# First context block in row pieces, x's norm factor moved to the exponentials, last values in thirds, two plain units fewer

**Profile.** One profiled execution on the slowest core, in us unless ns is written; L12 is line 12 of the kernel. 1 busy time (PEld: TensorE's weight loads), 2 busy tenths in 40 slices (PEclk: granted clock), 3 DMA queues, 4 the chain that ended last, 5 costly groups with the idle time before them and its releaser, 6 DMA issues.

```text
span 158.0 us, 2461 instructions
## 1 busy us (share of the span) xinstructions
PE 151.4 (96%) x801; PEld 109.1 (69%) x803; DVE 99.7 (63%) x244; ACT 94.8 (60%) x218; POOL 73.1 (46%) x68
## 2 busy tenths in 40 slices
PE   6799999999989999999999999999999988999993
PEld 2468887455657677868797877778697764455992
DVE  0476869988568585877887889787843236114332
ACT  3074548917025776896968959595976110997320
POOL 2100000399713776597796969879697101000000
PEclk9999999999999999999999999999999999999999
DMA  5999999999999999999999999999999970000001
GB/s 126 345 400 335 222 223 220 222 223 220 223 223 222 224 224 221 224 223 226 231 231 233 229 231 240 252 259 233 270 259 185 289 177 0 4 0 0 0 0 66
DMA packets 66444, 31.35 MB, mean 198 GB/s; under 512 B 23040, under 2 KB 64256, under 8 KB 66432
## 3 DMA queue, kind: packets, MB, share of 16 engines
q1 hardware_dynamic: 66288, 30.94, 96.4%
q10 hardware_dynamic: 144, 0.26, 0.6%
HBM read 25.43 MB, written 0.26 MB: 163 GB/s over the span
## 4 chain that ended last, share of the span: by engine, by line
PE 83%; issue 7%; DMA 3%; DVE 2%; POOL 2%; ACT 1%; POOLq 0%
PE bank L445 12%; PE bank L461 8%; PE bank L463 8%; PE bank L462 8%; PE bank L599 8%; PE bank L397 8%; PE bank L492 7%; PE bank L541 5%; PE bank L558 4%; PE bank L377 3%; DMA x_sb<-in_x 3%; PE bank L501 2%; PE bank L622 2%; PE bank L620 2%; POOL wt_lo L352 2%
## 5 line engine op out<-in xcount | busy, mean ns | idle before, releaser
L352 POOL TENSOR_TENSOR wt_lo<-turned_split,wt_hi 128x512 fp32r<-128x512 f32 x56 | 70.4, 1285 | 43.8 <-ACT wt_hi L653 43.7
L653 ACT ACTIVATE wt_hi<-turned_split 128x512 fp32r<-128x512 f32 x56 | 33.5, 622 | 0.2 <-DVE turned_split L781 0.2
L781 DVE STREAM_TRANSPOSE turned_split<-raw 128x512 f32<-128x512 f32 x49 | 32.1, 683 | 0.0
L461 PE MATMUL bank<-wt_hi,xT_hi 128*128 128x512 f32 x42 | 21.7, 516 | 0.0
L722 ACT ACTIVATE p_sb<-p_sb,s_negmax 128x128 f32<-128x128 f32 x32 | 12.5, 391 | 8.8 <-DVE s_negmax L879 8.8
L463 PE MATMUL bank<-wt_hi,xT_lo 128*128 128x512 f32 x42 | 16.5, 394 | 0.0
L462 PE MATMUL bank<-wt_lo,xT_hi 128*128 128x512 f32 x42 | 16.5, 392 | 0.0
L445 PE MATMUL bank<-turned_whole,xT_full 128*128 128x512 f32 x32 | 16.1, 595 | 0.1
L781 DVE STREAM_TRANSPOSE turned_whole<-raw 128x512 f32<-128x512 f32 x19 | 12.8, 680 | 1.4 <-PE bank L445 1.3
L788 DVE TENSOR_TENSOR wt_lo<-bank,wt_hi 128x512 fp32r<-128x512 f32 x16 | 10.6, 686 | 4.3 <-ACT wt_hi L645 4.2
L645 ACT ACTIVATE wt_hi<-bank 128x512 fp32r<-128x512 f32 x16 | 9.1, 602 | 6.8 <-PE bank L377 6.8
(11 more groups left out here) (122 smaller groups left out, 287.8 us busy)
## 6 DMA issues: line engine op xcount, KB each, us to landing
raw<-in_L_attn_w_qkv SPq DMA_DIRECT2D x36, 256.0 KB, 6.7
raw<-in_L_attn_w_dense SPq DMA_DIRECT2D x32, 256.0 KB, 6.6
raw<-in_ctx SPq DMA_DIRECT2D x3, 1024.0 KB, 9.8
ffn_wt<-in_L_attn_w_qkv SPq DMA_DIRECT2D x12, 256.0 KB, 7.0
raw<-in_ctx SPq DMA_DIRECT2D x4, 256.0 KB, 4.3
x_sb<-in_x ACTq DMA_DIRECT2D x1, 256.0 KB, 4.1
out<-raw SPq DMA_DIRECT2D x2, 128.0 KB, 1.8
ffn_wt<-in_L_ffn_W_gate SPq DMA_TRANSPOSE x1, 11.4
```

What stands on the lines that cost most here:

```text
L352: nc.gpsimd.tensor_tensor(wt_lo[:, n_split[u] % WT_SLOTS, :], turned(u), wt_hi[:, n_split[u] % WT_SLOTS, :].bitcast(F32), ALU.subtract).th ...
L461: nc.tensor.matmul(dst[:], hi, w_hi, start=first, stop=False)
L653: nc.scalar.activation(wt_hi[:, n_split[u] % WT_SLOTS, :], turned(u), ACT.Copy).then_inc(turned_hi_ready, 1)
L781: nc.vector.transpose(turned(u).rearrange("p (j b) -> p j b", b=32), part).then_inc(unit_turned, 1)
```

**Timings so far.**

| what | value |
|---|---|
| time, median of 3 | 159.61 us (159.56 to 159.84) |
| the profiled execution's own time, its span | 159.86 us, 158.0 us |
| TensorE busy in the span | 151.4 us (96%) |
| VectorE, ScalarE, GpSimd busy | 99.7, 94.8, 73.1 us |
| GpSimd busy in 56 to 64, 64 to 72, 72 to 80 us | 5.24, 5.99, 6.12 of 8 us |
| granted TensorE clock | 1.00 throughout |
| transfers | 31.35 MB, queues busy from the start to about 130 us |
| x lands; row tiles 1 and 2 of the first context block land | 4.8; 5.4, 6.1 us |
| 256-column split matmuls of the last projection | 0.12 us apart |
| three FFN weight transfers issued; first FFN matmul | 103.6, 112.5, 119.8; 134.8 us |

**Computes.**

```python
def attn(q):                       # after projection: 32 query heads, 8 key and value heads of 128
    qkv = q @ w_qkv.T              # w_qkv 6144 x 512
    ...                            # causal softmax per head
    return attn @ w_dense.T        # w_dense 512 x 4096
x = x + softmax(layernorm(x) @ ctx.T) @ ctx
x = x + attn(layernorm(x))
x = x + (silu(h @ W_gate.T) * (h @ W_up.T)) @ W_down.T    # h = layernorm(x), W_gate 1792 x 512
```

**Change tried.** The transposes of the first context block go to units of 256 rows x 256 columns instead of 512 x 128, so that units 0 and 1 are filled by row tiles 0 and 1. Its products are done as 256-column matmuls, high parts first, low parts of x later. Six filler matmuls go. x is centred but no longer scaled before its transposes; its factor is applied as the scale of the exponentials and in the negated maximum. The last block's values are made in columns of 256, 128 and 128, with x1's statistics in quarters. Blocks k1 and v1 have one plain unit each instead of two.

```diff
-WARM_UP, WARM_FIRST, WARM_NORM, WARM_LAST = 7, 6, 6, 9
+WARM_UP, WARM_NORM, WARM_LAST = 7, 6, 9
...
-        return WHOLE_MOST if kind in "kv" else WHOLE_LEAST
+        return WHOLE_MOST if kind in "kv" and i == 0 else WHOLE_LEAST
...
-        x_early, x_late = bank[7], bank[3:5]
-        norm_bank = [[bank[7], bank[6]], [bank[5], bank[6]], [bank[5], bank[6]]]
+        x_early, x_late = bank[7], bank[3:6]
+        norm_bank = [[bank[7], bank[6]], [bank[1], bank[6]], [bank[5], bank[6]]]
+        LATE_PARTS = [slice(0, D // 2), slice(D // 2, 3 * D // 4), slice(3 * D // 4, D)]
...
-                    mm = nc.tensor.transpose(tp_of[c][:, t * P:(t + 1) * P], raw[:, 0, t, c * P:(c + 1) * P], ident[:])
-                    if t == TB - 1:
+                    n = (c % 2 * 2 + t % 2) * P
+                    mm = nc.tensor.transpose(tp_of[t // 2 * 2 + c // 2][:, n:n + P], raw[:, 0, t, c * P:(c + 1) * P],
+                                             ident[:])
+                    if t % 2 and c % 2:
                         mm.then_inc(unit_transposed, 1)
+
+            def first_block_piece(u):
+
+                dst = x_scores[0][:, u // 2 * 2 * P:(u // 2 * 2 + 2) * P]
+                pair = u % 2
+                pe.wait_ge(normT_hi_ready, pair + 1)
+                for ready, w in ((hi_ready, wt_hi), (lo_ready, wt_lo)):
+                    pe.wait_ge(ready, u + 1)
+                    for c in range(2):
+                        nc.tensor.matmul(dst, xT_hi[:, 2 * pair + c, :], w[:, u, 2 * c * P:(2 * c + 2) * P],
+                                         start=(u == 0 and c == 0 and w is wt_hi), stop=False)
+
+            def first_block_low():
+
+                for u in range(TB):
+                    dst = x_scores[0][:, u // 2 * 2 * P:(u // 2 * 2 + 2) * P]
+                    pair = u % 2
+                    pe.wait_ge(normT_lo_ready, pair + 1)
+                    for c in range(2):
+                        mm = nc.tensor.matmul(dst, xT_lo[:, 2 * pair + c, :], wt_hi[:, u, 2 * c * P:(2 * c + 2) * P],
+                                              start=False, stop=(u == TB - 1 and c == 1))
+                    mm.then_inc(unit_used, 1)
...
             def late_values(b):
                 pe.wait_ge(x_pT_copied, b + 1)
-                for n in range(2):
-                    s = slice(n * D // 2, (n + 1) * D // 2)
+                for n, s in enumerate(LATE_PARTS):
                     for t in range(TB):
                         mm = nc.tensor.matmul(x_late[n][:, s], xpT_sb[:, b, t * P:(t + 1) * P], raw[:, b, t, s],
                                               start=(t == 0), stop=(t == TB - 1))
...
             pe.wait_ge(warm_ready, 1)
             warm_up(WARM_UP, bank[4])
             pe.wait_ge(consts_ready, CONSTS)
-            for t in range(TB - 1):
+            for t in range(2):
                 transpose_row_tile(t)
             transpose_norm(0)
-            transpose_row_tile(TB - 1)
-            warm_up(WARM_FIRST, bank[4])
+            for t in range(2, TB):
+                transpose_row_tile(t)
+            for u in range(TB):
+                first_block_piece(u)
             done[0] = TB
-            for u in range(NC):
-                transposes_to(u + LEAD + 1 if u > TB else u + LEAD if u >= 2 else 0)
+            transposes_to(TB + 2)
+            first_block_low()
+            for u in range(TB, NC):
+                transposes_to(u + LEAD + 1 if u > TB else u + LEAD)
                 product(u)
...
+            highs_to(1)
             for n in range(2):
                 norm_high(0, n, xT_hi)
...
-                                     accum_out=x_sum[:, b:b + 1]).then_inc(x_exp_ready, 1)
+                                     scale=rstd[:, 0:1], accum_out=x_sum[:, b:b + 1]).then_inc(x_exp_ready, 1)
...
-            norm(0, x_sb[:])
+
+            dve.wait_ge(dve_done, chain[0])
+            link(nc.vector.bn_aggr(mv[:, 0, :], stats[:, 0, :, :]))
+            for n in range(2):
+                s = slice(n * D // 2, (n + 1) * D // 2)
+                nc.vector.tensor_scalar(xn_sb[:, s], x_sb[:, s], mv[:, 0, 0:1], None,
+                                        ALU.subtract).then_inc(norm_ready, 1)
+            nc.vector.tensor_scalar(var_eps[:, 0:1], mv[:, 0, 1:2], EPS, None, ALU.add).then_inc(var_ready, 1)
+            lows_to(1)
+            for n in range(2):
+                norm_low(0, n, xT_lo, xT_hi[:].bitcast(F32))
             lows_to(TB)
-            for n in range(2):
-                norm_low(0, n, xT_lo, xT_hi[:].bitcast(F32))
...
-                    nc.vector.tensor_scalar(x_negmax[:, m:m + 1], x_runmax[:, m:m + 1], -1.0, None,
-                                            ALU.mult).then_inc(x_negmax_ready, 1)
+                    dve.wait_ge(rstd_ready, 1)
+                    nc.vector.tensor_scalar(x_negmax[:, m:m + 1], x_runmax[:, m:m + 1], rstd[:, 0:1], -1.0,
+                                            ALU.mult, ALU.mult).then_inc(x_negmax_ready, 1)
...
-            for n in range(2):
-                s = slice(n * D // 2, (n + 1) * D // 2)
+            for n, s in enumerate(LATE_PARTS):
                 dve.wait_ge(x_pv_done, NCTX + n)
                 link(nc.vector.scalar_tensor_tensor(out=x1_sb[:, s], in0=x_late[n][:, s], scalar=x_scale[:, 1:2],
                                                     in1=x1_sb[:, s], op0=ALU.mult, op1=ALU.add))
-                half_stats(1, n, x1_sb)
+                for k in ((0, 1), (2,), (3,))[n]:
+                    nc.vector.bn_stats(x1_stats[:, k, :], x1_sb[:, k * D // 4:(k + 1) * D // 4]).then_inc(dve_done, 1)
+                    chain[0] += 1
             dve.wait_ge(dve_done, chain[0])
-            link(nc.vector.bn_aggr(mv[:, 1, :], stats[:, 1, :, :]))
+            link(nc.vector.bn_aggr(mv[:, 1, :], x1_stats[:]))
```

More of the change, by code:

```diff
@@ L114, in perceiver_layer_kernel @@
         stats = sb("stats", [P, 3, 2, 6])
+        x1_stats = sb("x1_stats", [P, 4, 6])
         mv = sb("mv", [P, 3, 2])
@@ L280, in perceiver_layer_kernel @@
         STEPS = range(NC, NU)
-        AFTER_NORM = [0, NCTX]
         def due(step, stage):
@@ L302, in _ @@
                 if old is not None and old < NCTX:
-                    sp.wait_ge(x_pv_done, old + 1 if old < NCTX - 1 else NCTX + 1)
+                    sp.wait_ge(x_pv_done, old + 1 if old < NCTX - 1 else NCTX - 1 + len(LATE_PARTS))
                 elif old is not None:
@@ L316, in _ @@
                     sp.dma_start(part, quadrant_src(kind, i, q)).then_inc(raw_landed[slot], 16)
-            sp.wait_ge(x_pv_done, NCTX + 1)
+            sp.wait_ge(x_pv_done, NCTX - 1 + len(LATE_PARTS))
             wait_block_turned(sp, EARLY_BLOCKS - 1)
@@ L446, in product @@
                                      start=first, stop=False).then_inc(unit_used, 1)
-                elif b in AFTER_NORM:
-                    k = AFTER_NORM.index(b)
-                    pe.wait_ge(normT_hi_ready, 2 * k + c // 2 + 1)
+                elif b == NCTX:
+                    pe.wait_ge(normT_hi_ready, 2 + c // 2 + 1)
                     w_hi, w_lo = (w[:, n_split[u] % WT_SLOTS, :] for w in (wt_hi, wt_lo))
@@ L454, in product @@
                         for t in range(whole_units(b), TB):
-                            pe.wait_ge(normT_lo_ready, 2 * k + t // 2 + 1)
+                            pe.wait_ge(normT_lo_ready, 2 + t // 2 + 1)
                             w_hi = wt_hi[:, n_split[u - c + t] % WT_SLOTS, :]
@@ L682, in _ @@
             x_exp(NCTX - 1, 1)
-            nc.scalar.activation(x_shrink[:], x_runmax[:, 0:1], ACT.Exp,
+            nc.scalar.activation(x_shrink[:], x_runmax[:, 0:1], ACT.Exp, scale=rstd[:, 0:1],
                                  bias=x_negmax[:, 1:2]).then_inc(x_shrink_ready, 1)
@@ L817, in _ @@
                 half_stats(0, n, x_sb)
-            norm(0, x_sb[:])
-            lows_to(TB)
+            dve.wait_ge(dve_done, chain[0])
[6 more added lines that the diff above has]
+            lows_to(1)
             for n in range(2):
                 norm_low(0, n, xT_lo, xT_hi[:].bitcast(F32))
+            lows_to(TB)
             for u in range(NC):
```

**Forecast.** TensorE was taken to set the pace from 7.2 us to the last projection, but for x1's short norm. Gains of 1.65 + 0.2 + 0.34 = 2.2 us, with 0.2 allowed for small waits, gave 157.6 us, range 156.9 to 158.7.

**Effect.** The kernel now needs 1.0% less time.

The kernel after takes 158.28 us (median of 4 runs, 157.78 to 158.40), the kernel before 159.73 us beside it (4 runs). The ratio is 0.990, interval 0.9872 to 0.9928: 1.45 us or 0.9% faster. The forecast was 157.6 us, range 156.9 to 158.7. Of the 2.0 us expected some 0.6 are missing, and the question is where they went.

What follows compares the result with a forecast made beforehand.

Steps and rivals of the forecast that it cites:

- the score products start earlier: First context block: normalised x no longer waits for the root, first low parts start near 6.65 instead of 8.87; 1.65 us gained.
- the last piece: End of the first block: 0.25 us on TensorE, ahead of two transposed units and eight low matmuls.
- the 0.2 allowed for small waits: Whole sum: 0.2 us allowed for small waits between pieces, against a summed gain of 2.2 us.
- x's transposes come near 6.3, and the lows end near 9.9: First block: x's transposes near 6.3 us; four low parts (2.48 us) and x's two lows (0.74) end near 9.9.
- The strongest way to slower: First block and beyond: without fillers TensorE at 0.45 us per 512 columns, not 0.23; some 3 us, near 160.6; slower 0.06.
- The split units: Two plain units of 0.86 us become split ones of three times 0.23: 0.34 us less.
- GpSimd's two further lows: GpSimd gets two more lows of 1.29 us, but has over a fifth idle there and nine units' lead.
- The end's weight transfers land before they are needed: End of the kernel: weight transfers claimed to land before their use; no size given.
- The thirds: x1's norm after the last values: last add (0.48 us for 256 columns) and statistics become shorter, 0.2 us.
- Landing of contexts doesn't bind: First block: context landing claimed not to hold TensorE, since units 4 and 5 never waited; no size given.

Runs made afterwards that it cites:

- the new start alone: Kernel after with values in halves and two plain units in k1 and v1 again, keeping row pieces, centred x, factor in exponentials: 158.59 us, ratio 0.9926.
- the one that came to the projections first: Kernel after with two plain units in k1 and v1 again, all else as after: 158.58 us, ratio 0.9937.
- both versions: Kernel after, and it with two plain units in k1 and v1 again, each with one sixteenth of v1's weights loaded: 158.13 us and 158.38 us.

**Why the prediction was right, with a gain 0.6 us too large.**

**The main cause is as forecast: the score products start earlier.** The forecast argued that x needs only its mean before the transposes, and that pieces of 256 rows let the copies and lows begin with half of the first block. With the new start alone the kernel took 158.59 us against 159.71, 1.12 us of the 1.45 us that the whole change gained. With x scaled before its transposes again, all else new, it took 158.61 us, and the first block's products ended 0.68 us earlier than before, against 1.45 with the new start alone.

**The start was sized too large, in two terms.** The sum had VectorE's last low part of the first block end near 9.9 us, and behind it 0.25 us for the last piece of the product, 0.87 for two transposed units and eight low matmuls of 0.12 each: 12.0 us, where the kernel before stood at 13.68. That is 1.65 us, or 1.45 with the 0.2 allowed for small waits. The profiled run of the full change stood there at 12.56, a gain of 1.12. The transposed units and the low matmuls took 0.87 and 0.96 as forecast. The first wrong term is the last piece: 0.56 us from the end of the last low part to the transposes, and 0.55 or 0.56 in five other runs with the pieces. The 0.2 allowed covers most of that. So a run with x landing as before (statistics from 4.82 us) and its lows done at 9.85 gained just 1.45.

The second wrong term is "x's transposes come near 6.3, and the lows end near 9.9": it took all transposes at 0.44 us per four. In the profiled run, although x landed a little earlier (4.74), TensorE's eight loads for the first two row tiles took 1.57 us and x's four 0.87, nearly twice the usual, so x's copies started at 7.07, the last three lows at 8.29, and the lows ended at 10.18. In the five other executions of this start x's four took 0.46 or 0.47 us. From the start of x's statistics to the end of the lows it was 5.44 us in the profiled run, 5.23 in the one other execution with all eight tile loads slow, and 4.98 to 5.03 in the remaining four: the slow pace cost some 0.4 us, by the luck of that execution. The granted clock is the reason: its record in the trace begins at 7.10 us there, at the full 2.4 GHz, and at 3.97 to 5.83 us in the five others, and a load takes 0.23 us before that moment and 0.14 behind it. Before it the pace is that of 1.2 GHz; the 1.00 that the profile prints for this stretch stands where the record has no entry. The engine had run the same seven fillers from 1.19 us on in every run, in this one to 4.36, and idled 0.3 us before the first transposes. The Trainium skill, "TensorE: Matmul & The Clock Gate", Part 1, says that the moment at which the clock rises differs from run to run, since the monitor does not start with the kernel; these executions agree, with the tiles' loads at 0.14 us each from 4.39 us on in one, and loads of 0.23 us until 7.0 us in another. The spread here is 3.1 us.

**The fear of slow matmuls was half right.** The strongest way to slower was that without the six fillers TensorE would stay slow through the first block. It did not: the eight low matmuls took 0.96 us in all, full pace. Those fillers ran from 8.2 us on in the kernel before, later than the latest rise seen here, so leaving them out did not make the slow spell. But a spell like this one, until 7.10 us, the wait for the root would mostly have hidden before (an estimate: x's transposes began only at 7.17 us), and now it lies on the path.

**The split units were sized right.** Two plain units fewer save 0.33 us between the first projection and the first FFN matmul (89.69 against 90.02 us in runs that waited 0.4 us or less for weights), forecast 0.34. GpSimd's two further lows cost nothing that shows.

**"The end's weight transfers land before they are needed" failed.** TensorE came to its projections 1.25 us earlier, but the transfers came later than before: the last dense weights landed at 110.16 us, before at 108.26, and the gate weights' transfer, which stands behind all blocks, was issued at 104.90 us, before at 103.60. VectorE waited 3.9 us for dense weights, where it had waited for none, ScalarE's queue shifted, and the last q copy came 0.14 us late. In all that took back 0.18 us in the profiled run, and 0.32 in the one that came to the projections first. It is the late landing that counts, not the early start by itself: with the new start alone TensorE began its projections at 43.35 us, earlier than the 43.52 of the full change, the last dense weights landed at 108.91, and nothing was lost. With one sixteenth of one weight block loaded the loss was gone from the traces of both versions; the times, 158.13 for 158.28 us and 158.38 for 158.58, do not resolve it.

**The thirds gave 0.13 us net in the profiled run, 0.17 between two others, forecast 0.2.** The norm's path shortened by 0.21 to 0.23 us as expected, but the 24 value records of the thirds take 0.05 us more than the 16 of halves. The measured times do not resolve it: with halves again the kernel took 157.98 us, with thirds 158.28, and the intervals overlap.

**"Landing of contexts doesn't bind" held only just.** The forecast took it from the kernel before, where the second context block landed at 10.15 us and was wanted at 10.8. The new start wants it from about 10.0 us. It landed at 9.57 to 11.05 us; TensorE waited 0.9 us for it in one run, 0.2 in two, and not in the profiled run of the full change.

Together, in the profiled run: 1.12 + 0.13 + 0.34 - 0.18 = 1.41 us, the spans differ by 1.4, the medians by 1.45.

What stays open: why the dense weights land up to 2.4 us later in some runs with the new start than in the kernel before. The transfer queue waited for free slots some 5 us in all in these runs, and 0.8 before, but 6.3 in the run with the new start alone, which lost nothing. Open too is where the run with halves lost its 0.11 us, since its last q copy was on time, and how often TensorE's slow spell reaches x's transposes; it did in one of six profiled executions.

**What to carry to other kernels.**

An earlier start is worth its full size only as far as the transfers behind it allow: before counting a gain at the front through to the end, look at how long before their use the last blocks land, and in more than one execution, since here that moment moved by more than the gain. And what runs while an engine waits anyway hides its own slowness; once the wait is taken away, the pace of those instructions, here transposes at 0.87 or 0.47 us per four, is part of the sum. A profile's granted clock is a measurement only from its first entry on; the length of equal instructions is the cross-check.

**Not expected of the hardware.**

- The granted clock rose to full at any time from 3.97 to 7.10 us in eight executions that all began with the same seven fillers at 1.19 us. The same transposes at the start ran at either of two paces with it, 0.87 or 0.47 us for x's four loads, while the profile printed a granted clock of 1.00 for both.
- The landing of the second context block moved by more than the gain of some parts: in one execution the transposes of units 4 and 5 started without a wait at 10.25 us, in another they waited for it until 11.10.
